# A two-layer decoder on one core: quarters of the second combine moved behind the splits of maxima, token rows numbered by partition, router logits by chunk

## The chip, the cores and the metric

The kernel runs on one core of a Trainium2 chip. The metric is the device time of one execution in microseconds, lower is better. TensorE (PE) multiplies matrices; VectorE (DVE), ScalarE (ACT) and GpSimd (POOL) work on the results; SyncE (SP), ScalarE and GpSimd issue DMAs. The engines run on their own and wait for each other by semaphores.

## The reference, cut to what matters

Eight sequences of 256 tokens of 256 features pass through two layers of three parts each, with a layer normalisation behind every part:

```python
x = layernorm(x + L0_attn(x)); x = layernorm(x + L0_xattn(x, ctx)); x = layernorm(x + L0_ffn(x))
x = layernorm(x + L1_attn(x)); x = layernorm(x + L1_xattn(x, ctx)); x = layernorm(x + L1_ffn(x))
```

`L0_ffn` is a mixture of 8 experts run twice in a row (`LOOPS = 2`): the tokens are RMS-normalised, router logits give each token its two best experts, and the two gated expert outputs are added to the token. `L1_attn` is causal softmax attention over 16 heads of 16, `L1_xattn` a linear attention on the context, and `L1_ffn` again a mixture of 8 experts, two a token, beside a shared expert.

## The kernel before, in words

The 2048 tokens stay in SBUF as X, 128 partitions by 16 tiles (NT) by 256 features; tile t, partition p is token 128 t + p. A batch (sequence) is two tiles, a quarter four tiles, that is, two batches. The program runs in stages: attention block 0; the experts of layer 0, turn 0 and turn 1; attention block 1 (L1_attn and L1_xattn); the experts of layer 1.

**A routing** (`route_tokens`) transposes X in four blocks of four tiles, two chunks of 128 features each, in banks of PSUM that ScalarE copies out (in layer 0's first turn VectorE copies chunk 1). `logits(pe, b)` multiplies the router's weights, 32 columns, with a block of 512 tokens, chunk 0 and then chunk 1, into rows 32 b to 32 b + 31 of one bank, that is, with another strip of 32 columns of the array for each block. It is called for block b - 1 behind the transposes of block b, and for the last block at the end (lines 1734 to 1736). ScalarE copies the logits out (LGT, line 1634), TensorE transposes them back, and VectorE finds the two experts of every token and places each pair of token and expert in a list by expert (`place_pairs`). In layer 0 ScalarE writes the normalised rows of X to DRAM behind that copy (`store_rows`, four DMAs); in layer 1 SP stores X itself. In layer 1 the shared expert's products (line 1552) follow on TensorE.

**The expert tiles** (`expert_tiles`) take 39 tiles of 128 rows: GpSimd gathers rows by their token number (line 1748), four tiles ahead; TensorE transposes and multiplies, and GpSimd scatters the results to `results` in DRAM at row token, or 2048 + token for a token's second expert (line 1871). In both stores a row is 1 KB, and the token number 128 t + p + 1 comes from a constant table (`route_constants`).

**A combine** loads the two results of every token back (`token_loads` on SP: five pieces of 2, 2, 4, 4 and 4 tiles, two DMAs each, line 1761) and adds them, gated, to X (`token_sums`). The first combine stands in the routing of turn 1, the second at the start of block 1, the third at the end. In the second and third, statistics of the layer normalisation follow for each quarter (`quarter_statistics`), GpSimd makes the inverse root (`quarter_root`, line 1796), and VectorE normalises (`quarter_normalised`, line 1804).

**Block 1** is a pipeline written out by hand: in each turn every engine works on up to six batches at different stages, in a fixed order. TensorE transposes a batch (needs its quarter normalised), projects it, computes scores of the keys in three passes for the row maxima (`max_scores`), later the shifted scores (`weight_scores`) and the products with the values (`softmax_values`, lines 327 and 330). VectorE takes the maxima (`maxima`, line 437) and splits them into two bf16 parts (`split_maxima`, line 449), which TensorE transposes (`shifts`, line 316). ScalarE takes exponents, and GpSimd zeroes the weights of later keys (`later_weights`, lines 300 and 304); the value products wait for these masks. PSUM has eight banks, given to the steps in a fixed order (`tenants_1`): a step waits until the bank's tenant before it is drained.

On VectorE the first quarter's combine stands ahead of the turns, and the three others at the head of turns 0, 1 and 2, each with its normalising at its end. On GpSimd all four roots stand ahead of the turns:

```python
            for q in range(QUARTERS):
                quarter_root(pool, g, 0, q)
            for turn in range(NB + 4):
```

Of the kernel before, what the change touches and what calls it, by code (L numbers as in the profile page):

```python
# [26 lines left out]
P = 128  # L27
# [5 lines left out]
KC = D // P  # L33
TPB = S // P
NT = NB * TPB
# [1264 lines left out]
def route_constants():  # L1300

    rows = [np.tril(np.ones((E, E))).reshape(-1), E - np.arange(E), np.arange(P), np.arange(TILES), NT * P + 1 + np.arange(TILES) % 2]
    same = np.tile(np.concatenate(rows), (P, 1))
    token = np.arange(NT)[None, :] * P + np.arange(P)[:, None] + 1
    return np.concatenate([same, token], axis=1).astype(np.float32)


# [4 lines left out]
def route_tokens(nc, g, dram, layer, turn):  # L1312
# [2 lines left out]
    R, X = g.ring, g.X  # L1315
    k = g.moe + 1
    first_load = layer == 1 or turn == 0
    FC = 4


# [30 lines left out]
    def spread(col):  # L1351
        return col.unsqueeze(2).broadcast_to(each)

    def logits(pe, b):
        for c in range(KC):
            R.wait_drained(pe, ("zT", b, c))
        if b == 0:
            pe.wait_ge(g.rwn_ready, layer + 1)
            R.wait_free(pe, ("lg",))
        for c in range(KC):  # L1360
            last = pe.matmul(R.bank(("lg",))[rows_of(b), :], g.RWN[:, c, :], g.ZNT[:, c, BT * P * b:BT * P * (b + 1)], start=(c == 0), stop=(c == KC - 1))
        if b == BLOCKS - 1:
            R.filled(last, ("lg",))

    def token_logits(pe):
# [5 lines left out]
        R.filled(last, ("lt",))  # L1371

    def store_rows(eng, src, b):
        rows = g.rows_dram.rearrange("(t p) d -> p t d", p=P)
        eng.dma_start(rows[:, BT * b:BT * (b + 1), :], src[:, BT * b:BT * (b + 1), :]).then_inc(g.rows_stored, 16)

    def copy_transposed(eng, b, c):
# [192 lines left out]
    with nc.Block(no_gpsimd_drain=True) as block:  # L1570
# [153 lines left out]
        @block.tensor  # L1724
        def _(pe):
            for b in range(BLOCKS):
                if turn:
                    pe.wait_ge(g.g_used, b + 1)
                for c in range(KC):
                    R.wait_free(pe, ("zT", b, c))  # L1730
                    for t in range(BT):
                        last = pe.transpose(R.bank(("zT", b, c))[:, P * t:P * (t + 1)], X[:, BT * b + t, P * c:P * (c + 1)], g.IDENT[:])
                    R.filled(last, ("zT", b, c))
                if b:
                    logits(pe, b - 1)
            logits(pe, BLOCKS - 1)
            token_logits(pe)
            if layer == 1:
                shared_tensor(pe)
            else:  # L1740
                count(pe)

            if layer == 0:
                lists(pe)
# [9 lines left out]
def token_loads(sp, g, r):  # L1754

    sp.wait_ge(g.y_free, XSLOTS + (r + 1) * TILES)
    for k, (first, end) in enumerate(PIECES):
        q, t = divmod(first, QT)
        for n in range(2):
            at = (NT * n + first) * P  # L1760
            sp.dma_start(g.places[q][:, n, t:t + end - first, :], g.y_dram[at:at + (end - first) * P, :].rearrange("(t p) d -> p t d", p=P)).then_inc(g.g_loaded[k], 16)  # L1761


def token_sums(dve, g, step, r, q):
# [353 lines left out]
def attention_block_1(nc, g, dram):  # L2118
# [14 lines left out]
    with nc.Block() as block:  # L2133
# [11 lines left out]
        @block.gpsimd  # L2145
        def _(pool):
            pool.wait_ge(g.one_loaded, 11 * 16)

            def residual(b):

                pool.wait_ge(g.x1_ready, b + 1)
                pool.tensor_tensor(g.XP[b % 2][:], g.XB[b % 2][:], g.LB[:, 3:4, :].broadcast_to([P, TPB, D]), ALU.add).then_inc(g.xp_ready, 1)

            for q in range(QUARTERS):
                quarter_root(pool, g, 0, q)
            for turn in range(NB + 4):
                b0, b1, b2, b3, b4 = stages(turn, 5)
                if b1 is not None:
                    later_weights(pool, g, b1, 2, 0)
                    later_weights(pool, g, b1, 1, 0)  # L2160
                    later_weights(pool, g, b1, 0, 1)
                if b3 is not None:
                    residual(b3)
                if b1 is not None:
                    later_weights(pool, g, b1, 1, 1)
                if b4 is not None:
                    inverse_root(pool, g, "two", b4)
                if b0 is not None:
                    later_weights(pool, g, b0, 2, 1)
                if b1 is not None:  # L2170
                    inverse_root(pool, g, "one", b1)
                if b0 is not None:
                    later_weights(pool, g, b0, 0, 0)
# [46 lines left out]
        def _(dve):  # L2220
# [105 lines left out]
            def combined(q):  # L2326
# [3 lines left out]
                    chain.wait()  # L2330

                quarter_statistics(dve, g, step, 1, q)
                quarter_normalised(dve, g, 0, q)

            dve.wait_ge(g.residual_ready, 2 * QUARTERS)
            combined(0)
            for turn in range(NB + 5):
                b0, b1, b2, b3, b4, b5 = stages(turn, 6)
                if turn < QUARTERS - 1:
                    combined(turn + 1)  # L2340
                if b1 is not None:
                    maxima(dve, g, b1, 1, 1)
                    split_maxima(dve, chain, g, b1)
                if b2 is not None:
                    shared_keys(b2)
                if b3 is not None:
# [462 lines left out]
```

## Time and profile before

| | us |
|---|---|
| median of 3 runs (lowest to highest) | 1467.94 (1463.52 to 1473.27) |
| the profiled execution | 1465.05 |
| its span, first to last instruction | 1463.2 |
| TensorE busy | 1236.6 (85% of the span) |
| VectorE busy | 804.2 (55%) |
| ScalarE busy | 532.6 (36%) |
| GpSimd busy | 481.9 (33%) |

All times of the trace are microseconds from the start of the span. The mean granted clock of TensorE is 0.935 of full. Block 0 lasts to about 349, layer 0's routings start at 349 and 608, block 1 starts at 878, layer 1's routing at 1192, its expert tiles at 1308 and the last combine at 1427. In rows of a timeline the columns are start, duration, engine, line, operation, output and inputs, how many instructions are merged into the row, and in brackets the idle time ahead of it with what ended it.

### The profile page before, as it was taken

The page shows a single profiled execution, that of the slowest core. Times are in us where ns is not written, and L with a number is a line of the kernel's source. Part 1 is how long each engine was busy: PE and PEld are TensorE (multiplying, and loading weights), DVE is VectorE, ACT ScalarE, POOL GpSimd, SP SyncE. Part 2 cuts the span into 40 slices and gives each one's busy share as a digit, 9 for nine tenths or more (in the row PEclk, how much of TensorE's full clock was granted, in tenths as well). Part 3 has the DMA queues.
Part 4 walks back from the last instruction along what each step waited for, and adds up shares of the span by engine and source line. Part 5 has one row for each costly group of instructions (what it writes and reads, how often), then busy time and mean ns, then how long its engine had stood idle before and what let it go on. Part 6 is the DMA issues. An engine that isn't in the chain of part 4 may idle for free. (4 is left out here: it accounts for less than half of the span.)

```text
span 1463.2 us, 27803 instructions
## 1 busy us (share of the span) xinstructions
PE 1236.6 (85%) x10137; PEld 985.7 (67%) x10138; DVE 804.2 (55%) x1694; ACT 532.6 (36%) x1034; POOL 481.9 (33%) x554
## 2 busy tenths in 40 slices
PE   4769989986599999549999995499999969999990
PEld 3645555553599999529999984277777735569980
DVE  5588888873533333363333327647778845125447
ACT  1446777644222222252222221234543422104440
POOL 2245444523244333124443320111223210017751
PEclk9979999998699999769999997799999999999995
DMA  6000000006411111322311113000000034002225
GB/s 219 23 1 2 2 2 2 2 29 240 172 46 50 47 47 43 129 76 64 100 50 47 47 32 130 1 9 9 15 9 9 2 107 174 0 26 90 90 75 172
DMA packets 47204, 87.34 MB, mean 60 GB/s; under 512 B 7481, under 2 KB 30802, under 8 KB 45842
## 3 DMA queue, kind: packets, MB, share of 16 engines
q1 hardware_dynamic: 29618, 46.70, 9.2%
q0 software_dynamic: 11408, 31.74, 6.9%
q10 hardware_dynamic: 6096, 7.77, 1.5%
q8 instruction: 56, 0.92, 0.3%
q14 instruction: 26, 0.21, 0.0%
HBM read 62.47 MB, written 23.72 MB: 59 GB/s over the span
## 5 line engine op out<-in xcount | busy, mean ns | idle before, releaser
L2036 PE MATMUL psum<-ROWS_T,PLACE_G 128*128 128x128 f32 x3120 | 372.6, 278 | 1.9 <-DVE PLACE_G L1973 1.9
L2036 PEld LDWEIGHTS psum<-ROWS_T,PLACE_G 128*128 128x128 f32 x3120 | 362.7, 194 | 2.9 <-ACT ROWS_T L1920 1.3
L1871 POOL DMA_INDIRECT results<-YS,SIDX x117 | 122.4, 1046 | 273.3 <-ACT YS L1945 257.9
L1983 DVE TENSOR_TENSOR HH<-psum,SLT 128x512 f32<-128x512 f32 x78 | 54.0, 692 | 254.2 <-PE psum L2036 254.2
L1748 POOL DMA_INDIRECT XS<-rows,IDX x117 | 117.6, 1005 | 184.8 <-DVE IDX L1472 108.6
L2048 PE MATMUL psum<-EXPERTS,HH 128*128 x624 | 147.3, 380 | 0.0
L1945 ACT ACTIVATE YS<-psum 128x256 f32<-128x256 f32 x117 | 44.9, 383 | 263.5 <-PE psum L2048 263.5
L437 DVE TENSOR_REDUCE MX<-psum 128x4 f32<-128x1024 f32 (+1 forms) x96 | 112.9, 1218 | 22.8 <-PE psum L264 14.4
L2048 PEld LDWEIGHTS psum<-EXPERTS,HH 128*128 128x128 f32 x624 | 112.9, 191 | 12.1
L1973 DVE COPY PLACE_G<-EXPERTS 128x2048 f32 x78 | 97.3, 1250 | 28.5 <-issue 27.1
L1932 ACT ACTIVATE SLT<-psum 128x512 f32<-128x512 f32 x78 | 46.6, 597 | 88.3 <-PE psum L2036 88.3
L304 POOL TENSOR_SCALAR_AFFINE_SELECT PTS<-PTS 128x512 f32<-128x512 f32 x32 | 19.9, 644 | 127.4 <-ACT PTS L423 127.4
L1920 ACT ACTIVATE ROWS_T<-psum,NORMW 128x128 f32<-128x128 f32 x156 | 48.4, 365 | 29.7 <-PE psum L2023 29.6
L2023 PE MATMUL psum<-IDENT,XS 128*128 128x128 f32 x234 | 45.5, 278 | 13.4 <-DMA XS<-rows,IDX 6.8
L1552 PE MATMUL psum<-ZNT,W 128*128 128x512 f32 x128 | 55.8, 594 | 0.0
L717 ACT ACTIVATE EXPERTS<-psum 128x1024 f32<-128x1024 f32 x48 | 46.7, 1028 | 23.3 <-PE psum L1041 18.1
L423 ACT ACTIVATE PTS<-psum 128x1024 f32<-128x1024 f32 x48 | 45.8, 1026 | 19.2 <-PE psum L286 18.4
L389 ACT ACTIVATE LATE<-psum 128x512 f32<-128x512 f32 x48 | 28.6, 598 | 65.0 <-PE psum L330 33.3
L421 ACT ACTIVATE SHARED<-psum,PADK 128x1024 f32<-128x1024 f32 x48 | 51.0, 1125 | 2.6 <-PE psum L286 1.3
L2023 PEld LDWEIGHTS psum<-IDENT,XS 128*128 128x128 f32 x234 | 32.9, 143 | 25.4 <-issue 13.4
L1986 DVE SCALAR_TENSOR_TENSOR HH<-psum,BT,SLT 128x128 f32<-128x128 f32 x78 | 23.8, 347 | 38.1 <-PE psum L2036 38.0
L1552 PEld LDWEIGHTS psum<-ZNT,W 128*128 128x128 f32 x128 | 24.0, 190 | 29.4 <-issue 29.3
(383 smaller groups left out, 2253.3 us busy)
## 6 DMA issues: line engine op xcount, KB each, us to landing
EXPERTS<-in_wa SPq DMA_DIRECT2D x8, 1024.0 KB, 10.8
EXPERTS<-in_wb SPq DMA_DIRECT2D x8, 512.0 KB, 8.8
rows<-SHARED ACTq DMA_DIRECT2D x8, 512.0 KB, 6.2
WA<-in_wa SPq DMA_DIRECT2D x8, 512.0 KB, 8.8
X<-in_x SPq DMA_DIRECT2D x8, 256.0 KB, 11.0
EXPERTS<-in_ctxT SPq DMA_DIRECT2D x8, 256.0 KB, 2.7
SHARED<-results SPq DMA_DIRECT2D x4, 512.0 KB, 8.2
PLACE_J<-results SPq DMA_DIRECT2D x4, 512.0 KB, 8.7
```

The lines of the kernel that those rows point to most:

```text
L421: last = act.activation(dst, R.pair(name, half), ACT.Exp, bias=g.PADK[:, b, n // KC:n // KC + 1])
L437: R.drained(dve.tensor_reduce(dst, src, AX.X, ALU.max, negate=True), name, half)
L717: R.drained(act.activation(g.PTR[:, n, 2 * half:2 * half + 2, :], R.pair(("T", b, n), half), ACT.Copy), ("T", b, n), half)
L1552: last = pe.matmul(R.bank((which, n, f)), wt[:, at:at + P], g.ZNT[:, c, BT * P * n:BT * P * (n + 1)], start=(c == 0), stop=(c == KC - 1))
L1748: pool.indirect_dma_start(g.XS[:, j % XSLOTS, :], None, g.rows_dram, bass.IndirectOffsetOnAxis(ap=g.IDX[:, j:j + 1], axis=0)).then_inc(g.x ...
L1871: pool.indirect_dma_start(g.y_dram, bass.IndirectOffsetOnAxis(ap=g.SIDX[:, j:j + 1], axis=0), g.YS[:, j % XSLOTS, :], None).then_inc(g.y_s ...
L1920: last = act.activation(g.ROWS_T[:, c % 2, n, :], T[c % 2][:, P * n:P * (n + 1)], ACT.Copy, scale=g.NORMW[:, n:n + 1])
L1973: dve.tensor_copy(g.WCUR[:, c % 2, :, :].rearrange("p c n -> p (c n)"), g.WA[:, bass.ds(e, 1), :, :].rearrange("p a c n -> p (a c n)")).th ...
L1983: dve.tensor_tensor(g.HH[:, c % 2, :, :].rearrange("p f t -> p (f t)"), H3[c % 2][:, 0:FH], g.SLT[:, c % 2, :, :].rearrange("p f t -> p (f ...
L2023: last = pe.transpose(T[c % 2][:, P * n:P * (n + 1)], g.XS[:, slot, P * n:P * (n + 1)], g.IDENT[:])
L2036: last = pe.matmul(bank[:, P * f:P * (f + 1)], g.WCUR[:, c % 2, n, FH * half + P * f:FH * half + P * (f + 1)], g.ROWS_T[:, c % 2, n, :], s ...
L2048: last = pe.matmul(O[c % 2][:, 0:D], g.HH[:, c % 2, f, :], weights(g.WB, e, f, 0, D), start=(f == 0), stop=(f == FC - 1))
```

## The change

- Block 1, VectorE: the combine of a quarter (sums and statistics) and its normalising are separate calls. Quarters 0 and 1 stay where they were. The sums and statistics of quarters 2 and 3 move in turns 1 and 2 from the head of the turn to behind the split of the maxima, and their normalising moves to turns 2 and 3, behind the split there.
- Block 1, GpSimd: the roots of quarters 2 and 3 move from ahead of the turns into turns 1 and 2, between the masks of two batches.
- Token numbers are 16 p + t + 1 instead of 128 t + p + 1, and the rows in DRAM (`rows` and both halves of `results`) are read and written in that order, so that four tiles of a partition are 4 KB in a row.
- Where X is there as a whole (layer 0's first turn and layer 1), the logits come behind all transposes, chunk 0 of the four blocks and then chunk 1; in layer 0's second turn, where X arrives by quarters, they stay block by block.

```diff
-    token = np.arange(NT)[None, :] * P + np.arange(P)[:, None] + 1
+    token = np.arange(P)[:, None] * NT + np.arange(NT)[None, :] + 1
...
+    gathered = layer == 0 and turn == 1
...
-    def logits(pe, b):
+    def logits(pe, blocks):
         for c in range(KC):
-            R.wait_drained(pe, ("zT", b, c))
-        if b == 0:
-            pe.wait_ge(g.rwn_ready, layer + 1)
-            R.wait_free(pe, ("lg",))
-        for c in range(KC):
-            last = pe.matmul(R.bank(("lg",))[rows_of(b), :], g.RWN[:, c, :], g.ZNT[:, c, BT * P * b:BT * P * (b + 1)], start=(c == 0), stop=(c == KC - 1))
-        if b == BLOCKS - 1:
+            for b in blocks:
+                R.wait_drained(pe, ("zT", b, c))
+                if b == 0 and c == 0:
+                    pe.wait_ge(g.rwn_ready, layer + 1)
+                    R.wait_free(pe, ("lg",))
+                last = pe.matmul(R.bank(("lg",))[rows_of(b), :], g.RWN[:, c, :], g.ZNT[:, c, BT * P * b:BT * P * (b + 1)], start=(c == 0), stop=(c == KC - 1))
+        if blocks[-1] == BLOCKS - 1:
             R.filled(last, ("lg",))
...
     def store_rows(eng, src, b):
-        rows = g.rows_dram.rearrange("(t p) d -> p t d", p=P)
+        rows = g.rows_dram.rearrange("(p t) d -> p t d", t=NT)
...
-                if b:
-                    logits(pe, b - 1)
-            logits(pe, BLOCKS - 1)
+                if b and gathered:
+                    logits(pe, [b - 1])
+            logits(pe, [BLOCKS - 1] if gathered else range(BLOCKS))
...
-            at = (NT * n + first) * P
-            sp.dma_start(g.places[q][:, n, t:t + end - first, :], g.y_dram[at:at + (end - first) * P, :].rearrange("(t p) d -> p t d", p=P)).then_inc(g.g_loaded[k], 16)
+            rows = g.y_dram[NT * P * n:NT * P * (n + 1), :].rearrange("(p t) d -> p t d", t=NT)
+            sp.dma_start(g.places[q][:, n, t:t + end - first, :], rows[:, first:end, :]).then_inc(g.g_loaded[k], 16)
...
-            for q in range(QUARTERS):
+            for q in range(2):
                 quarter_root(pool, g, 0, q)
...
                 if b4 is not None:
                     inverse_root(pool, g, "two", b4)
+                if turn in (1, 2):
+                    quarter_root(pool, g, 0, turn + 1)
                 if b0 is not None:
                     later_weights(pool, g, b0, 2, 1)
...
                 quarter_statistics(dve, g, step, 1, q)
-                quarter_normalised(dve, g, 0, q)
 
             dve.wait_ge(g.residual_ready, 2 * QUARTERS)
             combined(0)
+            quarter_normalised(dve, g, 0, 0)
             for turn in range(NB + 5):
                 b0, b1, b2, b3, b4, b5 = stages(turn, 6)
-                if turn < QUARTERS - 1:
-                    combined(turn + 1)
+                if turn == 0:
+                    combined(1)
+                    quarter_normalised(dve, g, 0, 1)
                 if b1 is not None:
                     maxima(dve, g, b1, 1, 1)
                     split_maxima(dve, chain, g, b1)
+                if turn in (2, 3):
+                    quarter_normalised(dve, g, 0, turn)
+                if turn in (1, 2):
+                    combined(turn + 1)
                 if b2 is not None:
                     shared_keys(b2)
```

## Rows read from the trace of the kernel before

**Rows 1.** timeline of TensorE (PE), block 1: start us, us, engine line op, [idle before]

```profile
920.14 1.03 PE L316 MATMUL psum<-IDENTB,MP 128*128 128x128 bf16 x8 [7.09 <-DVE MP L449]
...
926.99 0.40 PE L281 MATMUL psum<-MT,TWO 32*128 32x512 bf16 x4 [1.49 <-DVE MX L437]
...
949.39 1.08 PE L327 MATMUL psum<-PTS,VS 128*32 128x256 f32 x8 [12.60 <-POOL PTS L300]
...
954.62 1.99 PE L359 MATMUL psum<-XT,SHARED 128*128 128x256 f32 x8
...
958.62 1.04 PE L349 MATMUL psum<-IDENT,LATE 128*128 128x128 f32 x8
...
964.66 0.40 PE L278 MATMUL psum<-MT,TWO 32*128 32x512 bf16 x4 [0.24 <-DVE MX L437]
```

**Rows 2.** timeline of VectorE (DVE), same stretch

```profile
910.14 1.66 DVE L1771 SCALAR_TENSOR_TENSOR X<-PLACE_J,GATE,X 128x256 f32<-128x256 f32 x4
...
915.40 0.17 DVE L1789 TENSOR_SCALAR TVE_N<-TMV_N 128x4 f32<-128x4 f32 x1
...
917.99 1.22 DVE L437 TENSOR_REDUCE MX<-psum 128x4 f32<-128x1024 f32 x1
...
919.78 0.30 DVE L449 TENSOR_TENSOR MP<-MX,MP 128x32 bf16<-128x32 f32 x1
...
937.37 1.22 DVE L437 TENSOR_REDUCE MX<-psum 128x4 f32<-128x1024 f32 x1
...
949.91 0.67 DVE L2267 TENSOR_REDUCE GK<-KE 128x32 f32<-128x512 f32 x1
...
959.69 0.37 DVE L458 RECIPROCAL RC<-psum 128x16 f32<-128x16 f32 x2 [8.00 <-PE psum L349]
...
962.16 2.36 DVE L437 TENSOR_REDUCE MX<-psum 128x8 f32<-128x1024 f32 x2 [1.31 <-PE psum L264]
```

**Rows 3.** timeline of GpSimd (POOL) and of ScalarE (ACT), same stretch

```profile
944.01 1.01 POOL L1796 TENSOR_TENSOR TRSTD_N<-TVE_N,TPOW 128x4 f32<-128x4 f32 x1 [27.36 <-DVE TVE_N L1789]
...
931.65 1.94 ACT L423 ACTIVATE PTS<-psum 128x1024 f32<-128x1024 f32 x2 [1.43 <-PE psum L286]
```

**Rows 4.** TensorE later in block 1, the same products without a stall ahead of them

```profile
978.82 0.64 PE L327 MATMUL psum<-PTS,VS 128*32 128x256 f32 x8
```

**Rows 5.** stretches: us, busy of PE, PEld, DVE, ACT, POOL, granted clock, DMA, GB/s

```profile
940.00:945.00 5.00, 0.00 (x0) 0.00 (x0) 3.79 (x14) 0.00 (x0) 0.99 (x2) 0.59 0.00 0
```

**Rows 6.** timeline of TensorE in layer 1's routing

```profile
1202.53 2.78 PE L1361 MATMUL psum<-ZNT,RWN 128*32 128x512 f32 x8
...
1206.49 10.04 PE L1552 MATMUL psum<-ZNT,W 128*128 128x512 f32 x23
```

**Rows 7.** layer 1's shared weights (L1586): duration ns, first and last issue, time to landing

```profile
L1586 SPq DMA_DIRECT2D W<-in_ws x3: 354/427/432, 1195.2 to 1196.0; - x3
...
DMA to landing us min/median/max: 3.8/5.5/6.5
```

**Rows 8.** timeline of ScalarE, then of GpSimd, in layer 0's first routing

```profile
350.99 0.57 ACT L1380 ACTIVATE SHARED<-psum 128x512 f32<-128x512 f32 x1
...
353.06 0.58 ACT L1380 ACTIVATE SHARED<-psum 128x512 f32<-128x512 f32 x1
...
362.72 0.60 ACT L1634 ACTIVATE LGT<-psum 128x512 f32<-128x512 f32 x1 [2.59 <-PE psum L1361]
...
382.35 1.11 POOL L1748 DMA_INDIRECT XS<-rows,IDX  x1 [17.89 <-DMA rows<-SHARED]
```

**Rows 9.** DMA queue q1: packets, MB, share of 16 engines, 600 to 680, then 345 to 400 us

```profile
q1 hardware_dynamic: 4256, 4.19, 16.1%
...
q1 hardware_dynamic: 2304, 8.61, 40.7%
```

**Rows 10.** timeline of VectorE, the loads it waits for in the first and the last combine

```profile
618.70 1.67 DVE L1771 SCALAR_TENSOR_TENSOR X<-ROOM,GATE,X 128x256 f32<-128x256 f32 x4 [2.50 <-DMA ROOM<-results]
...
1435.15 0.88 DVE L1771 SCALAR_TENSOR_TENSOR X<-PLACE_G,GATE,X 128x256 f32<-128x256 f32 x2 [2.38 <-DMA PLACE_G<-results]
```

## The prediction

> **What bounds the kernel now.** I read the page's busy shares by slice first: TensorE is at work for 85% of the span, so a gain has to come out of its holes or out of its own work. Then, hole by hole, the timeline of the engine that ends each. Three of the places that the change touches have holes.
>
> At the start of block 1 TensorE stands still twice. It waits 7.09 us for the split of the maxima and starts the shifts at 920.14 [rows 1]. VectorE ran the third combine (910.14 to the end of its normalising, about 917.99) ahead of the batch's last maxima and the split, which end at 920.08 [rows 2]. Then TensorE waits 12.60 us, until 949.39, for GpSimd's masks [rows 1]. GpSimd sat 27.36 us in `quarter_root` of quarter 3 and could mask only from 945.02 on [rows 3]: that root needs the fourth combine's statistics, which VectorE makes after 938.5 [rows 2], and the masks stand behind it on GpSimd's queue. ScalarE had made the last exponents of batch 0 by 933.59 [rows 3]. In the hole the granted clock is 0.59 of full, on the way down to the 1.2 GHz level [rows 5]; eight products then take 1.08 us where the same eight take 0.64 us later [rows 1, 4].
>
> In the routing of layer 1 and the first routing of layer 0 the logits end a serial stretch: ScalarE's copy of them starts at 362.72 and the shared products at 1206.49 [rows 6, 8]. In the combines VectorE waits for loads: 2.50 us at 618.70, 2.38 us at 1435.15 [rows 10].
>
> **Block 1, part by part.** Nothing is added: per late quarter one normalising (four instructions, 1.38 us), one root and 5.43 us of sums and statistics (910.14 to 915.57 [rows 2]) change places. I replay the start with the durations of before.
>
> Turn 1. The last maxima of batch 0 and the split, 2.09 us, now start at 910.14 and end at 912.23. TensorE was free from 920.14 - 7.09 = 913.05, so the first hole closes: -7.1. Queued behind on VectorE is the third combine, now without its root wait: 912.23 + 5.43 = 917.66; then two maxima of batch 1 (2.36 us [rows 2]) until 920.0. The scores that need their banks start then, instead of at 926.99 [rows 1]: -6.9. All else of the turn moves along; TensorE's last scores end at 949.39 - 12.60 - 6.9 = 929.9.
>
> Masks. The exponents end at 933.59 - 6.9 = 926.7. GpSimd's masks took 945.02 to 949.39, 4.4 us, and the first ones no longer wait for the last exponents, so they are done between 929 and 931.1. I take 930: the second hole closes too, -19.4. Root 2 stands behind them and needs one more us [rows 3], so 932.1 at the latest.
>
> Value products. They took 949.39 to 954.62 cold [rows 1]; by 0.64 against 1.08 they take 3.1. After them 4.0 us of projections lead to the outputs at 958.62 [rows 1], which come at 930 + 3.1 + 4.0 = 937.1: -21.5.
>
> Turn 2, where part is given back. VectorE ended turn 1's last maxima at 937.37 + 1.22 - 6.9 = 931.7 [rows 2]. Maxima and split, 2.09, end at 933.8, when root 2 (932.1) is there, so the added wait costs nothing; its cover is 1.7 us. Normalising 1.38, fourth combine 5.43: 940.6. Behind these are queued the keys' normalising (949.91 to 951.69) and the division (959.69 to 960.85) [rows 2], together 2.9, then maxima of 2.36: 945.9. TensorE is ready some 3 us sooner and waits, for the bank of those maxima, with the scores that before started at 964.66 [rows 1]. Net -18.7; from there TensorE sets the pace again, and VectorE's idle time in a turn (8.00 and 1.31 us [rows 2]) covers the last normalising in turn 3. Batches 4 and 6 are transposed turns later, so no transpose waits for the late normalising. On GpSimd root 3 now stands behind batch 1's masks, and only its own successor waits. Bounds: 7.1 (only the first hole closes) to 21.5 (nothing given back). **I take -18.6**, nearest to the replay.
>
> **Logits by chunk.** All transposes come first, then chunk 0 of four blocks, then chunk 1: four matmuls in a row go to four strips of 32 columns. In one strip after another, eight instructions of 512 columns took 2.78 us [rows 6]; eight of 256 over four strips took 0.64 [rows 4], so eight of 512 take about 1.28. What is left behind the last copy is chunk 1 and block 3 of chunk 0: 1.3 to 2.2 us.
>
> The Trainium skill, in TensorEngine Tiling (Array Packing), Key Properties, says that tiles run in parallel but that a change of tiling mode drains the array. By the drain alone, with no overlap, the sum below would lose about 4 us. Rows 4 show the overlap in this kernel.
>
> Layer 1: the old order ran eight instructions twice, so at least 2 x (2.78 - 1.28) = 3.0 goes, and more because transposes no longer stand behind logits. But the shared products need their weights: last issue at 1196.0 plus up to 0.43 and 6.5 us to landing [rows 7], 1202.5 to 1202.9, against 1206.49. So 0 to 4.0; **-3.7**, since behind it TensorE works without a hole.
>
> Layer 0, first routing: ScalarE needs 353.06 - 350.99 = 2.07 us a block for squares and a copy; the last copy can end at 353.64 + 4.14 = 357.8 instead of 362.72 - 2.59 = 360.13 [rows 8]. Plus 2.2 is 360.0 against 362.72: -2.7. But the first gather, at 382.35, waited last for the stores of the rows [rows 8], on engines that the weights keep full; they start earlier but share. 0 to 2.7; **-2.0**. The gathered second turn keeps its order: 0.
>
> **Rows numbered by partition.** Same DMAs, same queues (ten loads a combine on SP; four stores a routing, on ACT's queue in layer 0, on SP's in layer 1); a packet now may hold 2 or 4 KB of a partition instead of 1. In packets of about 1 KB (4.19 MB / 4256) a KB took 0.161 x 80 us x 16 / 4092 KB = 50 ns of an engine; in packets of 3.7 KB 0.407 x 55 x 16 / 8408 = 43 [rows 9]. 2 MB lie ahead of the wait at 618.70 and 1 MB ahead of that at 1435.15: 8 ns x 2048 / 16 = 1.0 and 0.5 us; behind them VectorE sets the pace. No row has this 16 KB pitch in HBM, so from +4 (both waits of rows 10 nearly double) to -3; **-1.5**. Gathers and scatters inside the expert loops go to other addresses, four tiles ahead of TensorE: 0.
>
> The Trainium skill, DMA: Bandwidth & Descriptors, Where 436 GB/s comes from, holds that for HBM to SBUF about 358 GB/s binds. By that larger packets bring little and this term is nearly 0. In rows 9 the weights run at 1024 B / 43 ns x 16 = 381 GB/s, so this case goes past it, and I keep the term.
>
> **Sum:** 18.6 + 3.7 + 2.0 + 1.5 = 25.8 us. The profiled execution took 1465.05 us (span 1463.2), 2.9 below the median of the runs, 1467.94. So 1439.3 beside that execution, and **1442** beside the median, which I forecast.
>
> **Rivals.**
> 1. *The stall moves on.* With the fourth combine behind the split, everything of turn 2 waits for VectorE, and root 2, behind the masks, has only 1.7 us to spare; if GpSimd or VectorE lag by a few us, each adds to the 3 us wait. For: VectorE is full from 931.7 to 945.9 in the replay. Against: its idle 8.00 us in that turn. Block 1 then gains 7 to 12: 1449 to 1454. Chance 0.14.
> 2. *The strips don't overlap here* (the change doesn't do what it says): then in layer 0 five of eight pairs, at 0.7 us, follow the last copy, -1.2 at most, and layer 1 gains nothing: 18.6 + 1.5 + 0.5, 1447. Rows 4 speak against. Chance 0.09.
> 3. *Slower: the pitch.* 128 streams, 16 KB apart, hit the same part of HBM and the result loads slow down. 4.19 MB take about 13 us now (50 ns x 4092 / 16). At half the rate each combine's loads take 26: about +10 in the first combine, where TensorE waits for every quarter, and +4 in each of the two others, where VectorE's statistics cover the rest, +5 for the stores of rows: 23, all the gain. So it decides from half the rate on; at a third the combines lose about 24, 12 and 12 and the stores 10: 1467.94 - 24.3 + 58 = 1502. For: nothing in this trace has that pitch. Against: the weights, whole partitions in a row 4 or 8 KB apart, run fastest of all [rows 9]. Chance 0.04.
>
> The Trainium skill's DMA page (Latency and other measured facts) tells of such a loss at large powers of two, but still gives full rate at 512 KiB; no run here shows it, and it keeps the third rival low.
>
> **Numbers.** Forecast (1434 to 1447) 0.70, rivals 0.14, 0.09, 0.04; 0.03 that nothing measurable happens. The best end takes the bounds that favour it: 21.5 + 4.0 + 2.7 + 3 = 31, 1437, and the runs shown scatter by 4 to 5 to either side of their median, so 1432; the upper end takes in rivals 1 and 2: 1454. About 1% (14.7 us) is what can be told from no change: under 1453 is faster. The forecast, rival 2 and half of rival 1: 0.87 faster; 0.09 the same; 0.04 slower.
>
> **What would show it.** Right: TensorE starts the second turn's shifts without a wait and has no wait of more than some 2 us at the value products; root 3 stands behind masks on GpSimd, not ahead of them; a wait of about 3 us appears at the scores that started at 964.66; the copy of the logits comes 2 to 5 us earlier after the start of both block-wise routings, and in layer 1 TensorE then waits for weights; q1's loads have packets of 2 to 4 KB, and the two waits of rows 10 are shorter. Wrong: VectorE waits for roots in turns 2 and 3, TensorE's holes reappear at the value products, the logits' instructions run one strip after another, or the loads take longer.

## The result and the profile after

The changed kernel took 1446.82 us (median of 4 executions, 1446.12 to 1451.95). The kernel before, run beside it, took 1470.2 (4 executions, 1463.52 to 1473.27). The ratio is 0.9849, with a 95% interval of 0.9824 to 0.9874: about 22 us, and 18.5 to 26 by the interval. The forecast was 1442, in a range of 1432 to 1454. The profiled execution took 1446.43 us, with a span of 1444.6.

All lines behind the changed places are one to three numbers higher in the new listing. The timeline of TensorE at the start of block 1, for [rows 1]:

```profile
914.37 0.61 PE L316 MATMUL psum<-IDENTB,MP 128*128 128x128 bf16 x8
...
921.34 0.40 PE L281 MATMUL psum<-MT,TWO 32*128 32x512 bf16 x4 [3.32 <-DVE MX L437]
...
932.12 0.64 PE L327 MATMUL psum<-PTS,VS 128*32 128x256 f32 x8
...
938.85 1.04 PE L349 MATMUL psum<-IDENT,LATE 128*128 128x128 f32 x8
...
945.46 0.63 PE L380 MATMUL psum<-IDENT,LATE 128*128 128x128 f32 x4 [1.23 <-DVE LATE L462]
...
947.73 0.40 PE L278 MATMUL psum<-MT,TWO 32*128 32x512 bf16 x4 [1.64 <-DVE MX L437]
```

Both long waits are gone: no bracket stands behind the shifts (914.37) or the value products (932.12), and these run in 0.64 us, not 1.08. Three short waits are new or longer: 3.32, 1.23 and 1.64. Behind the first the granted clock fell, to 0.57 over 922 to 926, and the 16 products of line 261 there took 2.09 us, where they took 1.15 in the kernel before; the same came with block 1 alone, but not with experiment 4's kernel, after the same wait. Block 1 began 0.8 us later than in the trace of before (its first memset at 879.68 against 878.91), so the last line is 17.7 us earlier, not 16.9.

VectorE in the same stretch, for [rows 2]:

```profile
913.41 0.30 DVE L449 TENSOR_TENSOR MP<-MX,MP 128x32 bf16<-128x32 f32 x1
913.54 1.67 DVE L1772 SCALAR_TENSOR_TENSOR X<-PLACE_J,GATE,X 128x256 f32<-128x256 f32 x4
...
918.88 2.35 DVE L437 TENSOR_REDUCE MX<-psum 128x8 f32<-128x1024 f32 x2
...
935.82 1.38 DVE L1805 TENSOR_SCALAR X<-X,TMV_N,TRSTD_N 128x256 f32<-128x256 f32 x4
937.11 1.67 DVE L1772 SCALAR_TENSOR_TENSOR X<-PLACE_J,GATE,X 128x256 f32<-128x256 f32 x4
...
942.45 0.68 DVE L2270 TENSOR_REDUCE GK<-KE 128x32 f32<-128x512 f32 x1
...
945.23 2.35 DVE L437 TENSOR_REDUCE MX<-psum 128x8 f32<-128x1024 f32 x2
```

The split now stands ahead of the combine (913.41, 913.54). The normalising at 935.82 waits for no root. Keys, division and maxima queue behind the fourth combine from 942.45 on, and that is what TensorE's last two waits are.

GpSimd, for [rows 3]. The root of quarter 3 runs at 959.59 behind the second batch's masks and nothing waits for it; the first batch's masks end at 931.6:

```profile
924.64 1.23 POOL L304 TENSOR_SCALAR_AFFINE_SELECT PTS<-PTS 128x512 f32<-128x512 f32 x2 [25.07 <-ACT PTS L423]
...
929.81 1.81 POOL L300 TENSOR_SCALAR_AFFINE_SELECT PTS<-PTS 128x512 f32<-128x512 f32 x3
931.59 1.01 POOL L1797 TENSOR_TENSOR TRSTD_N<-TVE_N,TPOW 128x4 f32<-128x4 f32 x1
...
959.59 1.00 POOL L1797 TENSOR_TENSOR TRSTD_N<-TVE_N,TPOW 128x4 f32<-128x4 f32 x1
```

TensorE in layer 1's routing, for [rows 6]: 16 logit products in 2.28 us behind one run of transposes, and then a wait for weights that the kernel before did not have:

```profile
1177.09 6.07 PE L1733 MATMUL psum<-IDENT,X 128*128 128x128 f32 x32 [7.76 <-PEq L2134]
1183.09 2.28 PE L1362 MATMUL psum<-ZNT,RWN 128*32 128x512 f32 x16
1186.05 0.66 PE L1371 MATMUL psum<-IDENT,LGT 128*128 128x128 f32 x4 [0.69 <-ACT LGT L1635]
1187.63 13.97 PE L1553 MATMUL psum<-ZNT,W 128*128 128x512 f32 x32 [0.92 <-DMA W<-in_ws]
```

VectorE in the first combine, for [rows 10]. The second piece is now waited for 2.97 us, where the kernel before waited 0.53 for it; the third 0.91, where it waited 2.50:

```profile
611.62 0.88 DVE L1772 SCALAR_TENSOR_TENSOR X<-ROOM,GATE,X 128x256 f32<-128x256 f32 x2 [10.57 <-DMA ROOM<-results]
...
616.38 0.88 DVE L1772 SCALAR_TENSOR_TENSOR X<-ROOM,GATE,X 128x256 f32<-128x256 f32 x2 [2.97 <-DMA ROOM<-results]
...
619.09 1.67 DVE L1772 SCALAR_TENSOR_TENSOR X<-ROOM,GATE,X 128x256 f32<-128x256 f32 x4 [0.91 <-DMA ROOM<-results]
```

How long each changed place took is best read between fixed marks, since everything ahead of a mark moves it: block 0, which the change does not touch, ended between 349.4 and 353.6 us in the 14 profiles of this study. The table has the differences of starts in the timelines, in us. "Layer 0" is from the first transpose of the first routing to the first expert product, "block 1" from its first memset to the first transpose of layer 1's routing, "layer 1" from there to its first expert product. The last column is the sum of VectorE's waits for the pieces of layer 0's combine.

| kernel | layer 0 | block 1 | layer 1 | waits in the combine | span |
|---|---|---|---|---|---|
| before | 37.83 | 313.59 | 117.54 | 13.55 | 1463.2 |
| changed | 36.04 | 297.41 | 114.11 | 14.45 | 1444.6 |
| block 1 only | 39.45 | 296.61 | 117.57 | 13.29 | 1451.1 |
| logits only | 37.67 | 316.46 | 113.94 | 12.72 | 1462.0 |
| numbering only | 39.51 | 317.57 | 117.78 | 14.36 | 1473.5 |

Where the code of a stretch is the same, the rows differ by up to 1.6 (layer 0, before and block 1 only) and 2.9 (block 1, before and logits only); that is the scatter of one profile. So the table's 16.2 us for block 1 stand clear of it, and its 1.8 for layer 0 hardly do.

### The profile page after: what moved, and what is told of

Same layout as the page of the kernel before. It is cut to its first block and busy times, and to the rows that moved or that the text cites. A ratio compares the mean times of both kernels' runs of the same rounds, so it can differ in the third digit from the quotient of the medians.

```text
span 1444.6 us, 27791 instructions
## 1 busy us (share of the span) xinstructions
PE 1231.0 (85%) x10137; PEld 986.8 (68%) x10138; DVE 801.8 (56%) x1694; ACT 532.3 (37%) x1034; POOL 481.8 (33%) x554
## 6 DMA issues: line engine op xcount, KB each, us to landing
X<-in_x SPq DMA_DIRECT2D x8, 256.0 KB, 11.2
```

## The experiments

All twelve were run beside the kernel before; ratios are to it. They ran in four groups: experiments 1 and 2; 3, 4, 5 and the first kernel of 6; the other three of 6; and 7. The medians of the kernel before lie up to 3.6 us apart between groups, so across groups the ratios are compared and not the times.

**1. One part at a time.** Three kernels, each with one of the diff's parts and the rest as before.

> The kernel before with the block-1 edits alone (VectorE's order and the roots on POOL; logits and numbering as before). Theory: the whole of block 1's gain is here. In the trace of the changed kernel the way from block 1's first value projection to its steady turns is 18.4 us shorter, so the time is 18.4 below the kernel before (1470 to about 1452), first hole before the shift products gone, value products without a wait, scores of the second turn 17 to 18 earlier. Rival: the gain of block 1 leans on quarters loaded sooner by the new numbering; then the first combine behind the split still waits for its piece and 2 us or more of the 18.4 are missing here and stand in the numbering's own run.

> The kernel before with the logits by chunk alone (first routing of layer 0 and routing of layer 1). Theory: layer 1 gains 3.2 (16 logit products in 2.3 us behind 32 transposes instead of four turns of 1.9), the first routing of layer 0 gains 1.8 up to its first expert product if the logits are what the first gather hangs on: 5.0 in all, about 1465. Rival: the first gather of layer 0 waits for the stores of the token rows and not for the logits; then the logits end 2.9 sooner there, the first expert product doesn't move, and the gain is 3.2, about 1467.

> The kernel before with the token rows numbered by partition alone. Theory: 0 to 1 us: fewer, longer packets, but the combines wait as long for their pieces as before (13.6 us and 11.3 us in the two that were looked at), so 1469 to 1470. Rival A: the stores of the token rows land sooner and the first gather of layer 0 with them, gain 1.8 (this is the rival of the run with the logits alone). Rival B: as the prediction had it, bigger packets cut the third piece's wait, gain 1.5. Rival C: rows 16 KB apart are slower to load, loss of 2 or more.

Measured: block 1 alone 1450.58, ratio 0.9867 (0.9844 to 0.9891); logits alone 1463.9, 0.9957 (0.9942 to 0.9972); numbering alone 1473.76, 1.0030 (1.0013 to 1.0047). The product of the three is 0.9854, the whole 0.9849. The gain of block 1 is all in its own edits (19 us by the medians; 296.61 against 313.59 to 317.57 in the table). The logits give 5.6, of which the table shows 3.6 in layer 1 and 0.2 in layer 0; the rest I can't place. The numbering by itself costs 4, which I had not in the theory; by the size its rival C fits, and experiments 5 to 7 ask why.

In layer 0 the table shows that neither part moves the first expert product by much alone. What GpSimd's first gather waited for last tells why; its line with block 1 alone, with the numbering alone, with the logits alone, and in the changed kernel:

```profile
385.41 1.11 POOL L1748 DMA_INDIRECT XS<-rows,IDX  x1 [16.64 <-DVE IDX L1472]
```

```profile
385.34 1.11 POOL L1748 DMA_INDIRECT XS<-rows,IDX  x1 [16.14 <-DVE IDX L1472]
```

```profile
382.59 1.11 POOL L1749 DMA_INDIRECT XS<-rows,IDX  x1 [21.12 <-DMA rows<-SHARED]
```

```profile
382.77 1.11 POOL L1749 DMA_INDIRECT XS<-rows,IDX  x1 [19.48 <-DMA rows<-SHARED]
```

With late logits the two end close together. In the kernel before the stores of the rows came last [rows 8], at 382.35 - 349.39 = 32.96 us after the first transpose; with block 1 alone and with the numbering alone it was the list of indices (IDX, behind the logits), at 33.30 and 32.89. Early logits bring the list forward, but not the gather: the stores now come last, as late as before, at 382.59 - 349.64 = 32.95. Only with early logits and the numbering does the gather start sooner, at 382.77 - 351.46 = 31.31. For layer 0 the second run's rival holds.

**2. Still later, and in pieces.** The short waits of turns 1 and 2 in the changed kernel are VectorE's combining. Batches 4 and 6 need it only turns later.

```
 POOL  turn 1, 2: quarter_root(turn + 1)     ->  turn 2, 4: quarter_root(turn // 2 + 1)
 DVE   turn 1, 2: combined(turn + 1)         ->  turn 2, 4: first sums ahead of divide_tokens,
                                                 second sums ahead of attention_sum,
                                                 statistics ahead of attention_sum (turn 2)
                                                 or read_state (turn 4)
       turn 2, 3: quarter_normalised(turn)   ->  turn 3, 5: quarter_normalised((turn + 1) // 2)
```

> The changed kernel with the last two quarters of block 1's combine moved later still and cut in pieces: third quarter in turn 2 (first sums ahead of the division, second sums and statistics ahead of the attention sum), normalised in turn 3; fourth quarter in turn 4 (sums ahead of the division and of the attention sum, statistics ahead of the state's reads), normalised in turn 5; roots on POOL in turns 2 and 4. Theory: what TensorE still waits for in turns 1 and 2 is VectorE's 5.3 us of combining (waits of 3.32, 1.23 and 1.64 us in the changed kernel's trace); these 6.2 us go, and the pieces of 1.7 to 2.0 us fit the waits of VectorE in the later turns (2.98, 1.66, 1.92), so at most 1 us comes back: 1441 to 1442 against 1446.8. Rival: later turns are so tight that each piece delays TensorE by most of its length (10.7 us of work in two turns); then 1446 to 1450.

Measured: 1441.49 (1441.14 to 1441.78), ratio 0.9806 (0.9786 to 0.9826), as the theory had it. TensorE's waits:

```profile
918.21 0.40 PE L281 MATMUL psum<-MT,TWO 32*128 32x512 bf16 x4 [1.48 <-DVE MX L437]
...
921.58 0.40 PE L278 MATMUL psum<-MT,TWO 32*128 32x512 bf16 x4 [0.49 <-ACT PTS L423]
...
940.71 0.40 PE L278 MATMUL psum<-MT,TWO 32*128 32x512 bf16 x4 [0.23 <-DVE MX L437]
...
969.37 0.40 PE L278 MATMUL psum<-MT,TWO 32*128 32x512 bf16 x4 [0.23 <-DVE MX L437]
```

Of 6.2 us, 2.2 are left (1.48, which is the maxima themselves, 0.49 and 0.23), and no later turn waits for the pieces. Block 1 took 292.70.

**3. Normalised in the same turn.** The changed kernel with this:

```
 DVE   turn 1, 2: combined(turn + 1); quarter_normalised(turn + 1)    (none in turns 2, 3 for the turn before)
 POOL  roots of quarters 0, 1, 2 ahead of the turns, of quarter 3 in turn 1
```

> The changed kernel, but each of the two later quarters is normalised at once behind its combine (as in the kernel before) and not a turn later; both still stand behind the split. POOL's third root goes back ahead of the turns, its fourth into turn 1. Theory: VectorE waits 1.2 us for the root and normalises for 1.4 ahead of the maxima, so TensorE's wait of 3.32 in the first turn becomes about 5.9, and the second turn's scores come another 1.2 later: block 1 is 3.8 longer, about 1450.6 against 1446.8. Rival: the wait is taken up by TensorE's later waits and VectorE's slack, and nothing changes (1446 to 1448); then only the place behind the split counts, not the turn of the normalising.

Measured: 1451.23 (1450.09 to 1453.13), ratio 0.9868 (0.9843 to 0.9892); block 1 302.73. The kernel of experiment 4, which is no different from the changed one and ran in the same group, took 1447.53: 3.7 less, where 3.8 was expected. The theory holds. TensorE's two waits in turns 1 and 2 that VectorE's root and normalising lengthen are 5.83 (5.9 was expected) and 2.45:

```profile
921.71 0.62 PE L281 MATMUL psum<-MT,TWO 32*128 32x512 bf16 x4 [5.83 <-DVE MX L437]
...
948.12 0.63 PE L380 MATMUL psum<-IDENT,LATE 128*128 128x128 f32 x4 [2.45 <-DVE LATE L462]
...
950.38 0.40 PE L278 MATMUL psum<-MT,TWO 32*128 32x512 bf16 x4 [1.63 <-DVE MX L437]
```

**4. Logits behind the transposes, but block by block.** The two loops of `logits` change places:

```
-        for c in range(KC):
-            for b in blocks:
+        for b in blocks:
+            for c in range(KC):
```

> The changed kernel, but the 16 logit products behind the transposes run block by block (four products in the same columns of the array after one another) and not chunk by chunk. Theory: what makes 16 products take 2.3 us is that neighbours lie in different column strips; block by block each border between two blocks alone overlaps, as in the kernel before where 8 products of two blocks took 2.78 us instead of twice 1.88 to 1.90. So 16 take 4.6 us in layer 1, 2.3 more; of that 0.9 is given back by the wait for weights, so about 1.4 on the time; in layer 0 the stores of the token rows hide it. About 1448.2 against 1446.8. Rival: the gain came from not changing between transposes and products, and 16 products take 2.3 to 2.8 us here too: 1446.8.

Measured: 1447.53 (1445.21 to 1449.24), ratio 0.9834 (0.9809 to 0.986), no different from the changed kernel's 0.9849. My theory fell, and the rival holds. In layer 1:

```profile
1185.65 2.27 PE L1362 MATMUL psum<-ZNT,RWN 128*32 128x512 f32 x16
1188.62 0.66 PE L1371 MATMUL psum<-IDENT,LGT 128*128 128x128 f32 x4 [0.69 <-ACT LGT L1635]
```

Sixteen products take 2.27 us in this order too, and the copy behind them starts as early (9.00 us from the first transpose to the copied logits' transposes, 8.96 in the changed kernel). Four strips run side by side in whatever order their products are queued; 2.27 is little more than the 1.88 that one strip's four took in the kernel before. What kept them apart there were the transposes, which use the whole array, between two blocks: but for those the order is the same as in the kernel before.

**5. The numbering, on top of the late pieces.** The version of experiment 2 with token rows numbered as before:

> The changed kernel with the last two quarters moved later in pieces (the version that took 1441.5), but with the token rows numbered as before. Theory: the numbering costs 1.2 us in layer 0's combine (waits of 14.2 to 14.5 us for its pieces against 12.7 to 13.6 without) and 0.9 at block 1's start, and it gives 1.5 to 2 at layer 0's first gather, where the logits are early and the stores of the token rows end last (first gather 30.8 to 31.3 us behind the first transpose against 33.0 without): in sum nothing, 1441 to 1442. Rival: the price seen in the run with the numbering alone (4.2 us) holds here too: 1437 to 1438.

Measured: 1442.59 (1437.46 to 1444.8), ratio 0.9801 (0.9776 to 0.9827), beside 0.9806 with the numbering: no difference. The parts were as expected: the first expert product came 37.29 us after the first transpose (35.52 with the numbering), the waits in the combine were 13.11 (14.20).

**6. Which loads take the second piece's time.** First the fourth and fifth pieces held back, then, on a later version, the third and all behind it:

```
+        if k == 3:
+            sp.wait_ge(g.g_loaded[1], (r + 1) * 32)
```

> The version that took 1441.5, but in each combine SyncE holds the loads of the third and fourth quarters until the second piece has landed. Theory: with the numbering the later pieces are issued sooner (10 issues in 6.2 us instead of 8.8) and share the engines with the second piece; held back they no longer do: the second piece's wait falls from 2.7 to 3.0 us to below 1 in layer 0's combine, by about 0.7 at block 1's start and 1 or more in the last combine, and the later pieces still come in time: 1437.5 to 1440. Rival: the rows of one partition 16 KB apart are slower to fetch by themselves; then the second piece's wait stays, and the held pieces come late: 1442 to 1446.

Measured: 1443.47 (1439.81 to 1445.0), ratio 0.9801 (0.978 to 0.9823). The second piece's wait stayed, so I took the rows' distance of 16 KB for the cause:

```profile
617.87 0.88 DVE L1774 SCALAR_TENSOR_TENSOR X<-ROOM,GATE,X 128x256 f32<-128x256 f32 x2 [3.30 <-DMA ROOM<-results]
...
620.43 1.67 DVE L1774 SCALAR_TENSOR_TENSOR X<-ROOM,GATE,X 128x256 f32<-128x256 f32 x4 [0.77 <-DMA ROOM<-results]
```

The next three ran together. The first is experiment 2 with the shared weights' loads of layer 1 ahead of two small ones (BIAS and B2); the second has the old numbering as well; the third is the first with the hold below.

```
+        if k == 2:
+            sp.wait_ge(g.g_loaded[0], (r + 1) * 32)
```

> The version with the last two quarters late and in pieces (1441.5), and in layer 1 the three loads of the shared experts' weights are issued ahead of two small loads (BIAS, B2) instead of behind them. Theory: with the logits early the shared products wait for the first weights (0.92 us in the changed kernel's trace, 1.2 to 1.7 in later ones), and where they wait over about 1.2 us the shared products start at half clock (first 32 in 15.7 instead of 14.0 us). Issued 0.95 us sooner, the wait falls below 0.8 and the 32 products stay at 14.0: 1 to 2.5 off the time, 1439 to 1440.5. Rival: the landing is set by the bandwidth that all loads of that moment share, not by the issue; then the wait stays above 1.2 and the time at 1441.5.

> The same, with the token rows numbered as before the change. Theory: as in the earlier pair, the numbering takes 1.0 in layer 0's combine, 0.8 at block 1's start and 0.4 in the last combine and gives 1.7 at layer 0's first gather; in sum it costs 0.5: 0.5 below the run beside it, not to be told from nothing. Rival: it costs 2 or more.

> The version with late quarters and earlier weights, numbered by partition, and SyncE issues the third and later pieces of a combine only when the first piece has landed. Theory now: the second piece's wait of 1.6 to 3.3 us belongs to rows that lie 16 KB apart and not to the pieces beside it, since holding the fourth and fifth left it at 3.3: it stays above 1.5 in layer 0's combine, and the later pieces come later (third piece's wait 0.8 becomes 1.5 or more): 1 to 3 slower than the run beside it. Rival: it is the third piece, issued right behind, that takes the engines from it; then the second piece's wait falls below 1 and the sum of the waits for the three pieces falls from about 14.2 to 13.2 or less.

Measured: 1439.83 (1435.14 to 1442.82), ratio 0.9792 (0.9763 to 0.9822); 1436.99 (1435.13 to 1439.34), 0.9774 (0.9746 to 0.9801); 1435.28 (1433.04 to 1437.12), 0.9766 (0.9738 to 0.9793). In the third, the second piece (611.50) is not waited for at all:

```profile
609.78 0.88 DVE L1774 SCALAR_TENSOR_TENSOR X<-ROOM,GATE,X 128x256 f32<-128x256 f32 x2 [10.67 <-DMA ROOM<-results]
...
611.50 0.88 DVE L1774 SCALAR_TENSOR_TENSOR X<-ROOM,GATE,X 128x256 f32<-128x256 f32 x2
...
616.02 1.67 DVE L1774 SCALAR_TENSOR_TENSOR X<-ROOM,GATE,X 128x256 f32<-128x256 f32 x4 [2.73 <-DMA ROOM<-results]
```

So the theory of the distance fell: rows just as far apart come at once when the third piece isn't beside them. The third piece takes the time, and its own wait grows; the sum of the waits is 13.40 against 13.92 in the first of the three. Block 1 and the last combine show no wait for a second piece either. Over all three combines VectorE waits 23.25 us for pieces here, and 24.65 to 28.63 in the six profiles with the numbering and nothing held. In the first combine little of that reaches the time: from the first load's issue to the start of block 1 it is 269.5 us, and 269.6 in the first of the three. In the last, which ends the kernel, it does: 34.3 us from the first issue to the end, against 35.3 to 36.5 in the six. This is one profile of the held kernel; the 4.5 us between the medians of the third kernel and the first also hold 2.1 us of layer 1, below, and the single executions of the two overlap.

The first of the three came out at the forecast time, but not by its theory: in its profile the wait is 1.04 and the 32 products still took 15.67 us. The second came out 2.8 below the first, but the single executions overlap, and the profiled ones lie the other way round (1435.36 and 1439.34): the pair gives the numbering no price.

The weights' loads were issued 0.8 to 0.9 us sooner after the first transpose of the routing, and the waits for them are 1.04, 0.87 and 0.56 us in the three, against 0.49 to 1.67 in the seven profiles with early logits and the old order. The moved loads help on average, but the wait still scatters by half a microsecond and more, and why is not shown. TensorE's first 32 shared products, in the same order of kernels:

```profile
1175.67 15.67 PE L1553 MATMUL psum<-ZNT,W 128*128 128x512 f32 x32 [1.04 <-DMA W<-in_ws]
```

```profile
1181.95 13.97 PE L1553 MATMUL psum<-ZNT,W 128*128 128x512 f32 x32 [0.87 <-DMA W<-in_ws]
```

```profile
1175.64 13.97 PE L1553 MATMUL psum<-ZNT,W 128*128 128x512 f32 x32 [0.56 <-DMA W<-in_ws]
```

**7. The hold without the numbering.** The last kernel with the token rows numbered as before:

> The version that took 1435.3 (late quarters, earlier weights, third piece held), with the token rows numbered as before the change. Theory: with the third piece held, the numbering has no price left in the combines (its second piece's waits were that price), and its gain at layer 0's first gather stays (35.5 to 36.0 us from the first transpose to the first expert product against 37.0 to 37.7 without): 1.4 to 1.7 slower than the run with it, 1436.5 to 1437. Rival: the hold helps the old numbering as much or more (its second piece waits 0.6 to 0.8, its third 1.8 to 2.6), and the two are equal or this one is faster: 1434 to 1435.5.

Measured: 1441.83 (1440.33 to 1442.86), ratio 0.9814 (0.9789 to 0.9838): slower, as the theory said, but by 6.5 us where it had 1.4 to 1.7 (7.0 by the ratios; the two ran in different groups). The first expert product of layer 0 came at 36.96 (35.59 with it), and the combine waited 13.89 (13.40). Over the three combines the waits are 24.21 (23.25); without the numbering and without the hold they are 23.58 to 26.02 in five profiles, so the hold alone changes nothing that can be seen. Another 2.5 us lie in layer 1: a wait of 1.34 for the weights, and 15.67 us for the products behind it. Nothing shows that this comes from the numbering, and 2.1 us of the profiled pair's difference lie in block 0, which is the same in both.

```profile
1181.89 15.67 PE L1553 MATMUL psum<-ZNT,W 128*128 128x512 f32 x32 [1.34 <-DMA W<-in_ws]
```

What the numbering is worth in all is not settled. Between kernels that differ in it alone the medians moved by +4.2, -1.1, +2.8 and -6.5 us (positive: slower with it); the second and the fourth pair ran in different groups, and by the ratios they are +0.7 and -7.0. Two of its parts repeat. With early logits, the first expert product of layer 0 comes 35.52 to 36.04 us after the first transpose in seven profiles with the numbering and 36.95 to 37.67 in four without. The waits in the combine, nothing held, are 13.43 to 14.45 in six profiles with it and 12.72 to 13.68 in five without.

## Why the prediction was right, and where not

**Block 1** was forecast at -18.6. From the projection of batch 1's queries (905.48 and 906.97) to the scores of the second turn the two traces differ by 18.4. Over the whole block this pair differs by 16.2 only: 0.7 are lost ahead of that projection, and 1.5 behind, nearly all among products at the block's end. Both stretches are the same in the two kernels; at the end it is the granted clock, last but two in these rows (as in [rows 5]):

```profile
1177.40:1182.90 5.50, 4.59 (x28) 3.59 (x28) 4.84 (x11) 1.68 (x3) 0.00 (x0) 1.00 0.00 0
```

```profile
1160.40:1167.30 6.90, 5.99 (x28) 5.11 (x28) 4.79 (x10) 1.68 (x3) 0.00 (x0) 0.75 0.00 0
```

These are the same 28 products, in the kernel before at a granted clock of 1.00 and in the changed one at 0.75. The medians of experiment 1 (19 us for block 1 alone) side with the larger figure. The replay's steps came out one by one. The first hole closed. The scores behind the maxima moved by -6.4, relative to block 1's start, for -6.9. The value products began at 932.1, without waiting for masks; the replay's 930, shifted by the later start, is 931. It had not reckoned with products at a lower clock behind the wait of 3.32 us. The value products ran at full clock, and the outputs came at 938.85 (937.1 before the shift). The give-back of 3 us stands in the trace as 1.23 + 1.64 = 2.9, and experiment 2, which moves the third and fourth combine out of the way, takes it away but for 0.23. Rival 1 did not happen: root 2 was there at 932.6, three us ahead of the normalising. Experiment 3 adds that the part of the edit that moves the normalising is worth 3.7 of the 18, by the two waits.

**Logits, layer 1**, forecast -3.7: 3.4 in the profiled pair, and the wait for weights appeared (0.92). The size was right and a part of the reason was not. I had the order of chunks as what lets strips overlap. Experiment 4 shows that it is the grouping behind the transposes, in either order. Rival 2 fell with it. The Trainium skill, in TensorEngine Tiling (Array Packing), Key Properties, says that different tiles can load and multiply in parallel; the 16 products in 2.27 us agree.

**Layer 0's first routing**, forecast -2.0: 1.8 in the profiled pair, and that the size fits is luck. I had the stores end sooner because they start sooner. They did start sooner with the logits alone, and ended no sooner: the first gather came at 32.95 us, where it had come at 32.96. What brought it forward to 31.31 is the numbering, whose stores go in longer packets (in 340 to 400 us the profile counts 3222 packets where before had 4756, for the same bytes). I had booked the numbering for the combines alone. With the numbering alone the longest of the stores took 8.5 us from issue to landing, where it took 11.2 in the kernel before. That longer packets win the stores a larger share from the weight loads is argued, not shown. The Trainium skill's DMA: Bandwidth & Descriptors, Queues, rings and completion order, says that an engine goes round its queues a packet at a time, which would do it.

**Loads in bigger packets**, forecast -1.5 (+4 to -3): this is the term that failed, in its sign. The step was that packets that cost an engine less time shorten the wait ahead of VectorE by as much. The engines' time did fall: q1's share of the 27 us from 598 to 625 went from 47.7% to 44.5% for the same 4.19 MB. But VectorE needs the second piece first, and the third, which is issued right behind it, now takes the time from it. The waits moved from the third piece to the second and their sum rose by 0.9 in the profiled pair, and by 0.8 between the means of the profiles with and without the numbering; over all three combines it rose by 0.9 and 2.3. That the third piece is the cause experiment 6 shows, by taking it away. Why it takes more than before is not shown. SyncE issues the ten loads in 6.1 us instead of 8.7, but only 0.3 us of that lie in the six loads of the first three pieces (2.71 instead of 3.02), so an earlier third piece is a weak reason; another is that its packets are now 4 KB beside the second piece's 2 KB, where all had 1 KB. That is 2.4 us (1.5 not gained, 0.9 lost) of the difference between 25.8 and the measured 22 to 23. The third rival, the pitch, did not come true: with the third piece held, the second, whose rows lie 16 KB apart as before, is not waited for.

The Trainium skill, DMA: Bandwidth & Descriptors, Where 436 GB/s comes from, has about 358 GB/s as the limit for loads from HBM. It would have made this term zero, nearer than mine. The rate itself isn't what the trace shows: slices of that same stretch of the changed kernel reach 401, 431 and 407 GB/s.

The view is of the 27 us from 598 to 625, in 40 slices:

```profile
GB/s 0 194 0 0 0 0 0 0 0 194 0 67 128 0 0 0 161 258 358 361 252 146 130 228 319 340 385 401 431 407 358 334 394 340 310 170 103 42 0 0
```

**The sum.** The profiled pair differs by 18.6 us, less than the medians, and less than the 22.7 that its parts above add up to: besides the 2.2 us that block 1 lost as said, block 0, which is the same in both, took 2.1 us longer in the profile of the changed kernel. So the parts are read from single profiles that scatter by as much as the smaller of them; block 1 is clear of that, and layer 1 repeats.

## What to carry to other kernels

When an engine's queue holds work with a far deadline ahead of work that another engine waits for, move the far one by its real deadline and cut it to the length of the waits it is to lie in: behind the split it gave 18 us, in pieces in later turns 5 to 6 more. A wait placed ahead of other work on a queue (the root ahead of the masks) holds up all that stands behind it: here 12.60 us of TensorE. And a faster transfer of everything need not bring the piece that is needed first any sooner: here it came later, until the larger loads behind it were held back. With the rows numbered by partition the hold paid in the last combine, by one profile; with the old numbering it changed nothing that can be seen.

## What the runs showed of the hardware that was not expected

- Products of 32 columns of the array overlap across the four strips whether they are queued strip by strip or in turn: 16 in 2.27 and 2.28 us, and 1.88 to 1.90 for the four of one strip between transposes of the whole array.
- Loads with 2 or 4 KB in a row instead of 1 KB leave SyncE's queue faster: six loads in 2.71 us instead of 3.02, four in 3.43 instead of 5.71.
- The first 32 shared products of layer 1 took 13.97 us after waits for weights of 0.49, 0.56, 0.87, 0.92 and 1.22 us, and 15.67 after 1.04, 1.20, 1.34, 1.41, 1.48 and 1.67. In the profile with the 1.67 the granted clock of the 20 us from there was 0.91, with the 0.92 it was 1.00. So a longer wait mostly goes with 1.7 us more for the products, but it does not decide it alone: 1.22 went with the short time and 1.04 with the long one. In experiment 7 the longer wait and the longer products are 2.5 us.
